# A two-layer graph network: the adjacency block is loaded in two column halves

### Which function is being tuned?

```python
h = relu(layernorm(x))                       # layer 0: attention
ht  = (h @ W).reshape(N, 4, 256).transpose(1, 0, 2)
src = einsum('hnd,hd->hn', ht, a_src);  dst = einsum('hnd,hd->hn', ht, a_dst)
e   = leaky_relu(src[:, :, None] + dst[:, None, :], 0.01) + adj[None]
x   = x + einsum('hij,hjd->hid', softmax(e, -1), ht).mean(axis=0)
h = relu(layernorm(x))                       # layer 1: mean over neighbours
A = (adj != 0);  deg = A.sum(axis=0)
x = x + A @ (h @ W1 + b1) / deg[:, None]
```

### Which lines change?

The load of a block's adjacency (128 x 2048 float32) is issued as two DMAs of 1024 columns each, into the same buffer and on the same semaphore. In the loop the first half is issued in slot h = 1, where the whole was, and the second in slot h = 2, each behind that slot's low transpose. The loads of blocks 0 and 1 are issued as two halves in the old place. VectorE waits for both halves at once, with doubled counts.

```diff
-            sp.dma_start(ADJ[:, 0, :], adj[0:P, :]).then_inc(adj_in[0], 16)
+            for half in range(2):
+                c = slice(N // 2 * half, N // 2 * (half + 1))
+                sp.dma_start(ADJ[:, 0, c], adj[0:P, c]).then_inc(adj_in[0], 16)
...
-            def load_adj(ib, parity):
+            def load_adj(ib, parity, half):
                 if isinstance(ib, int) and ib == 1:
                     sp.wait_ge(pieces_ready, 1)
                 else:
                     sp.wait_ge(probs_lo_ready, 4 * ib - 4)
                     passed(ib)
-                sp.dma_start(ADJ[:, parity, :], adj[bass.ds(ib * P, P), :]).then_inc(adj_in[parity], 16)
+                c = slice(N // 2 * half, N // 2 * (half + 1))
+                sp.dma_start(ADJ[:, parity, c], adj[bass.ds(ib * P, P), c]).then_inc(adj_in[parity], 16)
...
-                if h == 1 and not (isinstance(ib, int) and ib + 2 >= NB):
-                    load_adj(ib + 2, parity)
+                if 1 <= h <= 2 and not (isinstance(ib, int) and ib + 2 >= NB):
+                    load_adj(ib + 2, parity, h - 1)
...
-            load_adj(1, 1)
+            load_adj(1, 1, 0)
+            load_adj(1, 1, 1)
...
             def mask_rows(ib, parity):
-                vec.wait_ge(adj_in[parity], 8 * (ib - parity) + 16)
+                vec.wait_ge(adj_in[parity], 16 * (ib - parity) + 32)
...
             def logits(u, ib, h, parity):
                 if h == 0:
-                    vec.wait_ge(adj_in[parity], 8 * (ib - parity) + 16)
+                    vec.wait_ge(adj_in[parity], 16 * (ib - parity) + 32)
```

### Where does the old version spend its time?

The page is one execution under the profiler, slowest core; times in us unless marked ns, Lnnn a source line. Parts: engine busy times, 40 slices in busy tenths (PEclk is TensorE's granted clock), DMA queues, the critical chain, the costliest instruction groups (busy, mean ns, idle before and its releaser), DMA issues.

```text
span 611.3 us, 9010 instructions
## 1 busy us (share of the span) xinstructions
PE 532.1 (87%) x2991; PEld 304.0 (50%) x2991; DVE 456.6 (75%) x604; ACT 461.6 (76%) x391; POOL 30.9 (5%) x64
## 2 busy tenths in 40 slices
PE   6799669988979898987979898988989799777996
PEld 6333224544536444544545454544545356455885
DVE  5836675887969786979869897888788597363984
ACT  5647775999778977989897997889799696253861
POOL 4000000000000000000000000000000000000211
PEclk9879999999979998999989998999999799888999
DMA  8235151999999999999999999999999999932111
GB/s 321 67 88 200 35 103 32 208 200 217 197 234 196 223 183 220 224 198 235 203 229 200 232 207 218 225 206 230 202 231 205 214 188 202 233 108 83 43 43 43
DMA packets 300319, 108.91 MB, mean 178 GB/s; under 512 B 284748, under 2 KB 295372, under 8 KB 297724
## 3 DMA queue, kind: packets, MB, share of 16 engines
q1 hardware_dynamic: 300296, 108.62, 83.1%
HBM read 30.90 MB, written 6.39 MB: 61 GB/s over the span
## 4 chain that ended last, share of the span: by engine, by line
SPq 34%; PE 24%; ACT 11%; issue 10%; DMA 10%; DVE 8%; DVEq 0%; POOLq 0%; POOL 0%; ACTq 0%
SPq L296 14%; SPq L304 13%; PE ps_relu L804 9%; DMA probs_hi_t<-probs_hi 8%; PE ps_acc L738 7%; ACT logits L529 4%; ACT probs_hi L537 2%; SPq L314 2%; ACT ps_relu L521 2%; DVE probs_lo L943 2%; PE ps_acc L747 2%; DVE logits L934 2%; PE ps_acc L714 1%; PE ps_h L714 1%; DMA hidden_in<-hidden_scratch 1%
## 5 line engine op out<-in xcount | busy, mean ns | idle before, releaser
L738 PE MATMUL ps_acc<-h_w_split,probs_hi_t 128*128 128x512 f16 x1024 | 254.7, 395 | 44.8 <-DMA probs_hi_t<-probs_hi 43.3
L738 PEld LDWEIGHTS ps_acc<-h_w_split,probs_hi_t 128*128 128x128 f16 x1024 | 96.0, 101 | 165.7 <-issue 41.3
L521 ACT ACTIVATE ps_relu<-dst_rows,src_bias 128x2048 f32<-128x2048 f32 x64 | 126.0, 1968 | 63.8 <-DVE small L934 63.6
L934 DVE CUSTOM_DVE_ANT_0 logits<-ps_relu,adj_rows 128x2048 f32<-128x2048 f32 x48 | 109.9, 2290 | 51.8 <-PE ps_relu L724 49.4
L747 PE MATMUL ps_acc<-h_w_split,probs_lo_t 128*128 128x256 f16 x1024 | 122.3, 273 | 0.0
L943 DVE SCALAR_TENSOR_TENSOR probs_lo<-logits,small,probs_hi 128x2048 f16<-128x2048 f32 x48 | 112.7, 2348 | 6.8 <-ACT probs_hi L537 6.8
L747 PEld LDWEIGHTS ps_acc<-h_w_split,probs_lo_t 128*128 128x128 f16 x1024 | 100.1, 98 | 24.1 <-DMA probs_lo_t<-probs_lo 0.4
L537 ACT ACTIVATE probs_hi<-logits,small 128x2048 f16<-128x2048 f32 x48 | 95.5, 1989 | 0.0
L529 ACT ACTIVATE logits<-logits,small 128x2048 f32<-128x2048 f32 x48 | 95.5, 1989 | 0.0
L804 PE MATMUL ps_relu<-hidden_split,mask_columns 128*128 128x512 f32 x256 | 63.0, 407 | 5.1 <-DVE hidden_split L1032 5.1
L804 PEld LDWEIGHTS ps_relu<-hidden_split,mask_columns 128*128 128x128 f32 x256 | 49.6, 195 | 17.0 <-DVE hidden_split L1032 5.8
(11 more groups left out here) (93 smaller groups left out, 380.9 us busy)
## 6 DMA issues: line engine op xcount, KB each, us to landing
adj_rows<-in_adj SPq DMA_DIRECT2D x16, 1024.0 KB, 6.2
dst_rows<-dst_scratch SPq DMA_DIRECT2D x3, 1024.0 KB, 7.0
x_all<-in_x SPq DMA_DIRECT2D x4, 512.0 KB, 5.7
x<-in_x SPq DMA_DIRECT2D x16, 128.0 KB, 2.5
x_scratch<-x SPq DMA_DIRECT2D x16, 128.0 KB, 1.9
hidden_scratch<-hidden SPq DMA_DIRECT2D x16, 128.0 KB, 2.2
out<-out_rows SPq DMA_DIRECT2D x16, 128.0 KB, 1.7
x_in<-x_scratch SPq DMA_DIRECT2D x1, 1792.0 KB, 8.0
```

Source lines behind the costliest of these rows:

```text
L521: nc.scalar.activation(R[:, :], D[:, h, :], ACT.Relu, scale=(1.0 - SLOPE) / SLOPE, bias=src[:, bass.ds(u, 1)]).then_inc(relu_ready, 1)
L738: last = nc.tensor.matmul(ACC[parity][:, :], TA[:, e, b, :], H[:, h, b, :], start=(h == 0 and b == 0), stop=False)
L934: nc.vector.tensor_tensor_reduce(out=logits_of(h, parity), in0=R[:, :], in1=ADJ[:, parity, :], scale=-1.0, scalar=3.0e38, op0=ALU.add, op1 ...
```

### How long did it take before?

| | before |
|---|---|
| time, median of 3 | 614.47 us |
| profiled execution, its own time | 613.44 us |
| its span in the profile | 611.3 us |
| busy: TensorE / VectorE / ScalarE | 87% / 75% / 76% |
| mean busy share of the 16 DMA engines, 127 to 525 us | 1.06 |
| chain that ended last: Sync's queue / TensorE / ScalarE | 34% / 24% / 11% |
| adjacency load, 1024 KB: issue to landing, median | 6.2 us |
| high / low transpose: issue to landing, median | 4.6 / 4.5 us |

### What happened to the run time?

Slower: a run takes 0.89% more time than it did.

The changed kernel takes 620.09 us (median of 4 runs, 617.95 to 620.55), the kernel before in the same session 614.09 us (median of 4, 613.09 to 615.48). The ratio is 1.0089 with a 95% interval of 1.0057 to 1.0121: slower, by about 5.5 us (0.0089 x 614). The profiled execution took 617.95 us, its span is 615.9 us; the one of the kernel before took 613.44 us.

What follows compares the result with a forecast made beforehand. The prediction took the DMA queue's own round as the bound: about 5 us gained from smoother order, less 1.4 us for added issues, net about 4 us less, 610.5 us; 8 times in 10 between 601 and 620 us.

Steps and rivals of the forecast that it cites:

- What bounds: In the one DMA queue: its own round sets the pace, 27.65 us from load to load in one block, 26.90 in the next.
- an earlier transpose: First high transpose behind the load: lands some 2 us earlier, but not worth 14 times 2 us; the second half holds the next.
- The gain from a smoother order: Queue's round in the loop: every block comes to about 26.9 us, 0.35 us less on average in 14 blocks, about 5 us.
- The price of splitting: In the full queue: one more issue per block costs perhaps 0.1 us, 1.4 us in all; bytes unchanged.
- The way to the other side: Second half lands late for the new block's first logits: 0.5 us stall per block plus extra issues, about 621 us.

### Why was the prediction wrong?

The time was forecast at 610.5 us, in a range from 601 to 620 us, faster; it came out at 620.09 us, slower by 0.89%.

**The main cause.** The kernel is bound by the DMA engines, and two loads of 512 KB keep them longer than one of 1 MB. In the packet records of the two profiled executions the adjacency takes 53.9 us of each engine instead of 49.6 us, 4.3 us more; these executions are 4.5 us apart (617.95 and 613.44 us), the medians 5.5 us, with an interval of 3.5 to 7.4 us. That the engines' time bounds was shown by leaving one half of the load out from the third block on: 22.1 us less in the engines gave 19.6 us less in all (593.84 us). That the 4.3 us are the whole loss is argued from the sizes and not shown: at the rate of that run they are worth 3.8 us (an estimate, 4.3 x 19.6 / 22.1), and in the thirteen rounds from the third block's load to the last one's the changed kernel takes 7.3 us longer, of which the adjacency's packets are 4.0 us, while 2.7 us come back outside these rounds. No run tells the rest.

**What bounds: right.** The prediction held that the queue's own round sets the pace and that an earlier transpose would not be worth its 2 us, since the next one is held by the second half. Both are seen. In the block looked at, TensorE started on the transpose behind the load 7.03 us after the load's issue (318.79 - 311.76) instead of 8.50 us (317.54 - 309.04), 1.5 us earlier where some 2 us were forecast; its stall there fell from 3.16 to 1.42 us, and the waits moved to other units: 38.2 us in 19 waits before, 35.4 us in 32 waits after, and 12.5 us for the relu term, where there was no such wait before.

**The gain from a smoother order: the step that failed.** The prediction took the block of 26.90 us for the normal one and that of 27.65 us for one spoiled by the stall, and counted 0.35 us of gain in each of 14 blocks, 5 us. Less the 1.4 us for the added issues that is 3.6 us, so 610.9 us; the forecast rounded it to 4 us. The shorter of two neighbours was taken for what every block could reach; nothing showed that the stall made the longer one long. The mean of the two, 27.28 us, is that of nine blocks before. A stall of TensorE is not time lost where the engines are full, and they were: their mean busy share from 140 to 470 us was 1.05 before and after (it can pass 1, as packets overlap in the records). Nine blocks took 28.03 us each after: TensorE's stall behind the load was smaller, and the round was 0.75 us longer instead of 0.35 us shorter.

**The price of splitting: mis-sized.** It was put at 0.1 us per block for one more issue, 1.4 us in all; no run shows that term, and no term stood for the load's own time in the engines, which was taken as unchanged with the bytes. No price of an issue showed: with a small store of 8 KB put behind the whole load the kernel was faster, 610.88 us, ratio 0.9932. What grew is the load in the engines, 4.3 us. Cut to rows of 4 KB but left in one DMA it costs 1.7 us (616.54 us, ratio 1.0028); cut in two DMAs it costs 4.6 to 5.5 us wherever the second one stands, with intervals that overlap. Why two take more engine time than one in the same rows (52.4 to 54.6 us against 51.4) was not isolated. The attempt, two loads of whole 8 KB rows, had to write 64 partitions each and took 630.5 us.

**The way to the other side: right in its time, wrong in its mechanism.** The prediction named 621 us, by a second half that lands too late for the new block's logits; its own terms, 0.5 us in each of 14 blocks and 1.4 us, give 622.9 us. That the time came out near it is luck. It does land late, and VectorE waits 47.3 us for it. But with the second half issued right behind the first, that wait was gone and the time 619.28 us; with VectorE's wait moved to the next head it was 618.65 us; with the second half put ahead of the low transpose, some 2 us earlier, 619.56 us. The kernel before took 613.87 us beside them. The wait took the place of a wait for TensorE (43.4 us before, 3.2 us after), and taking it away won nothing.

The Trainium skill, page "DMA: Bandwidth & Descriptors", section "Measured (HBM→SBUF, 128 partitions, SWDGE, issued from GpSimd)", has the rule to batch DMAs to at least 1 MiB. This case agrees in direction for loads that Sync issues: the same bytes in 512 KB pieces took 53.9 instead of 49.6 us per engine. Part of that goes with the shorter rows: one load of 1 MB in rows of 4 KB took 51.4 us.

### What carries over to other kernels?

Where the DMA queue hardly rests, ask of a change what it does to the engines' time for the same bytes, by packet size, partitions and pieces, and only then to the order; a landing that came 1.5 us earlier was worth nothing here. A large new wait in the trace is no cause until it is seen whose place it took: count from a fixed event of the same round, or take the wait away. The shorter of two neighbouring rounds is not what all of them can reach; take the mean of several, and price a gain only when it is shown what made the longer one long.

### What did the runs show that was not expected?

- One DMA more can make a kernel faster: a store of 16 rows of 512 B directly behind each 1 MB load gave 610.88 us for 614.81 us. The load's packets took 46.1 instead of 49.6 us per engine. Why is open: the transposes' packets that started while a load was under way took 12.1 instead of 13.4 us per load, summed over the 16 engines, which is a small change, and the thirteen rounds of the profiled execution are no shorter (357.8 for 357.9 us), so its trace doesn't show where the time was won.
- An 8 KB packet of the load takes 309 ns at the median, but its mean in the loop is 437 ns and its 95th percentile over 1,100 ns. The same load's packet time is thus not fixed by its bytes: in the same rows and partitions it took 49.6 us per engine, and 46.1 us with the small store.
- Two loads of 64 partitions for one of 128 nearly doubled the median packet (599 for 309 ns) and cost 15.2 us over 16 blocks.
